# Multiplications into an unread bank at the heads of four expert stages

## What was changed

A helper issues n matmuls of 128x128 by 128x512: the identity as weights, the first 512 columns of X as the moving data, into a bank of PSUM that nothing reads before it is written again. It waits for nothing and signals nothing. A dense stage has ten ahead of the wait for its loads and two between the bias products and the first turn. A sparse stage has four ahead of its first block, four and eight ahead of the two counts, eight and five behind them, and five at the start of its second block.

```diff
+def keep_running(nc, k, bank, n):
+    for _ in range(n):
+        nc.tensor.matmul(bank, k.ident[:, :], k.X[:, 0:8, :].rearrange("p t c -> p (t c)"), start=True, stop=True)
...
+            keep_running(nc, k, gate_ps[:, :], 10)
             pe.wait_ge(small_loaded, 16 * N_SMALL)
             pe.wait_ge(raw_loaded, 32)
             for p in range(PAIRS):
...
             last.then_inc(biased, 1)
+            keep_running(nc, k, gate_ps[:, :], 2)
             pe.wait_ge(router_loaded, 16)
             turn(0)
             turn(1)
...
+            spare_ps = psi("spare_ps", [P, 512])
...
+                keep_running(nc, k, spare_ps[:, :], 4)
                 pe.wait_ge(router_loaded, 16)
                 pe.wait_ge(below_loaded, 16)
...
                         product(h, g)
+                    keep_running(nc, k, spare_ps[:, :], (4, 8)[h])
                     counts(h)
+                    keep_running(nc, k, spare_ps[:, :], (8, 5)[h])
...
+                keep_running(nc, k, up_ps[0][0][:, :], 5)
                 turn_x(0)
                 for b in range(SLOT_BLOCKS):
```

## The computation

```python
# blocks 0 and 1 ("dense" stages ffn0, ffn1): 8 experts, hidden 256, top 2
xn = (t - mean) * rsqrt(var + LN_EPS)
logits = x @ Wr + br                      # 8 experts
xe = xn[None] * ln_g[:, None] + ln_b[:, None]
h = gelu(einsum('end,edh->enh', xe, W1) + b1[:, None])
y = einsum('enh,ehd->end', h, W2) + b2[:, None]
out = (weights[:, :, None] * take_along_axis(y_tok, top_idx)).sum(1)

# blocks 2 and 3 ("sparse" stages ffn2, ffn3): 8 experts, hidden 682, top 2
h = silu(einsum('nc,ehc->neh', flat, w1)) * einsum('nc,ehc->neh', flat, w3)
y = einsum('neh,ech->nec', h, w2)
out = einsum('ne,nec->nc', gates, y)
t = t + out
```

## Where the time went without the edit

| What | Value |
|---|---|
| Measured | median 2137.9 us, 2129.09 to 2138.62 |
| Profiled execution | 2133.45 us, span 2131.6 us |
| Busy: TensorE, VectorE, ScalarE, GpSimd | 1499.5, 1203.9, 950.2, 593.4 us |
| Mean granted TensorE clock | 0.821 of full |
| Granted clock, 0 to 2131.6 us in slices of 20 us | 0.59 in 60:80, 0.50 in 520:540, 0.50 in 1160:1220, 0.50 in 1720:1780; 1.00 in the middle of each expert stage |
| Second dense stage | turns from 517.86 us, first up product at 537.79 us |
| Eight router products (L624) there | 1.73 us; in the first dense stage at 74.52 us 0.96 us |
| First count of the second part of ffn2 | starts 1210.86 us, the second count at 1212.30 us |
| GpSimd stores rows in ffn2 | from 1176.81 us; TensorE busy 9.42 of 20 us in 1340:1360 |

### Its profile

One profiled execution on the slowest core, in us unless ns is written; L12 is line 12 of the kernel. 1 busy time (PEld: TensorE's weight loads), 2 busy tenths in 40 slices (PEclk: granted clock), 3 DMA queues, 4 the chain that ended last, 5 costly groups with the idle time before them and its releaser, 6 DMA issues. The chain is left out here.

```text
span 2131.6 us, 55344 instructions
## 1 busy us (share of the span) xinstructions
PE 1499.5 (70%) x23457; PEld 1014.4 (48%) x23457; DVE 1203.9 (56%) x2418; ACT 950.2 (45%) x1715; POOL 593.4 (28%) x591
## 2 busy tenths in 40 slices
PE   2699995996899973212231389799926546989993
PEld 2433332445333333101011378689926535878893
DVE  5663335756543346668888655455564175545554
ACT  2466663432666653235213245455513343545552
POOL 0100000001000000000000677776434046777742
PEclk8699997997899985555555589999968757999997
DMA  1222220001222210000000155455456304645554
GB/s 43 67 68 71 79 71 22 1 0 31 71 74 70 78 47 0 0 0 0 0 0 4 39 180 173 146 173 177 148 139 141 70 24 144 171 145 176 176 168 157
DMA packets 109206, 178.36 MB, mean 84 GB/s; under 512 B 38074, under 2 KB 66490, under 8 KB 108450
## 3 DMA queue, kind: packets, MB, share of 16 engines
q1 hardware_dynamic: 91682, 156.85, 26.1%
q0 software_dynamic: 17280, 17.99, 2.6%
HBM read 150.06 MB, written 24.70 MB: 82 GB/s over the span
## 5 line engine op out<-in xcount | busy, mean ns | idle before, releaser
L1295 PE MATMUL ffn_up_ps<-ffn_turned,ffn_weights 64*64 64x256 f32 (+1 forms) x6816 | 450.2, 366 | 5.5 <-DMA ffn_weights<-in_ffn_weights 3.0
L1405 DVE TENSOR_TENSOR ffn_hidden<-ffn_silu,ffn_up_ps 128x512 f32<-128x512 f32 (+1 forms) x426 | 273.3, 643 | 309.3 <-ACT ffn_silu L1376 301.9
L892 POOL DMA_INDIRECT slots<-ffn_rows,ffn_slot x256 | 254.6, 995 | 534.0 <-DVE ffn_slot L1005 386.0
L746 ACT ACTIVATE ffn_hidden<-ffn_up_ps,ffn_b 128x512 f32<-128x512 f32 x512 | 310.1, 688 | 158.3 <-PE ffn_up_ps L638 158.1
L1376 ACT ACTIVATE ffn_silu<-ffn_up_ps 128x512 f32<-128x512 f32 (+1 forms) x426 | 239.2, 562 | 247.4 <-PE ffn_up_ps L1295 242.0
L1265 POOL DMA_INDIRECT results<-ffn_yout,ffn_xin x284 | 272.0, 958 | 148.3 <-DVE ffn_yout L1391 74.5
L1295 PEld LDWEIGHTS ffn_up_ps<-ffn_turned,ffn_weights 64*64 64x64 f32 x6816 | 286.0, 135 | 32.7 <-issue 9.2
L638 PE MATMUL ffn_up_ps<-ffn_T,ffn_up_w 64*64 64x512 f32 x2048 | 255.6, 603 | 5.5 <-ACT ffn_hidden L746 5.5
L662 PE MATMUL ffn_y_ps<-ffn_hidden,ffn_down 64*64 64x512 f32 x2048 | 252.0, 603 | 6.5 <-DVE ffn_gated L530 6.0
L1310 PE MATMUL ffn_y_ps<-ffn_hidden,ffn_weights 64*64 64x128 f32 x5680 | 219.3, 270 | 0.1
L1310 PEld LDWEIGHTS ffn_y_ps<-ffn_hidden,ffn_weights 64*64 64x64 f32 x5680 | 199.5, 133 | 20.2 <-issue 0.9
(11 more groups left out here) (415 smaller groups left out, 2102.6 us busy)
## 6 DMA issues: line engine op xcount, KB each, us to landing
ffn_weights<-in_ffn_weights SPq DMA_DIRECT2D x142, 544.0 KB
ffn_gates<-gate_rows SPq DMA_DIRECT2D x128, 256.0 KB
ffn_xin<-slots SPq DMA_DIRECT2D x142, 66.0 KB
sht_mix<-in_sht_weights SPq DMA_DIRECT2D x8, 1024.0 KB, 8.5
results<-ffn_yout,ffn_xin POOLq DMA_INDIRECT x284
slots<-ffn_rows,ffn_slot POOLq DMA_INDIRECT x256, 2.2
D<-results SPq DMA_DIRECT2D x16, 256.0 KB, 5.3
ffn_second<-results SPq DMA_DIRECT2D x16, 256.0 KB, 5.7
```

What stands on the lines that cost most here:

```text
L746: nc.scalar.activation(hidden[:, n % 2 * UNITS + j, :], up_ps[j][:, :], ACT.Gelu, bias=b1[:, bias_at:bias_at + 1], scale=1.0).then_inc(hid ...
L892: nc.gpsimd.indirect_dma_start(k.slots, bass.IndirectOffsetOnAxis(slot[c][:, tile:tile + 1], 0), rows[c][:, tile, :], None).then_inc(row_s ...
L1295: last = nc.tensor.matmul(up_ps[w][n % 2][out, at - first:at - first + width], weights[inputs, b % WEIGHTS, square * CH:(square + 1) * CH] ...
L1405: nc.vector.tensor_tensor(hidden[:, b % 2, first:end], silu[:, n % 2, 0:end - first], up_ps[1][n % 2][:, 0:end - first], ALU.mult).then_in ...
```

## Measured

New time over old: 0.9907, so faster.

The changed kernel took 2115.38 us (median, 2106.93 to 2118.16) against 2131.41 us (2126.45 to 2138.62) for the kernel before, timed anew beside it: a ratio of 0.9907, interval 0.9885 to 0.9929. By the ratio that is 20 us (15 to 25) or 0.9% faster; the two medians alone lie 16 us apart. The forecast was 4 us, 2133 us with a range from 2120: the direction was right, and the size was too small by a factor of four to five.

The account below looks back on a forecast made before the run. The span was taken to move only where a stage head sits on the chain: 2 us gained in the second dense stage, nothing in the first, 1 us per sparse stage, about 4 of 2137.9 us. Forecast 2133 us, range 2120 to 2143.

Parts of the forecast that it names:

- Some 5 us at the higher clock, since it did not last in the first dense stage: Second dense stage, turns and router products: eight products take 0.96 us high, 1.73 us low, so the high stretch saves 5 us.
- The first dense stage has its high stretch already, nothing gained: First dense stage: the clock rose by itself near 73 us, mostly gone in 76 to 80 us, so the gain is nothing.
- The two take 3.8 us in a gap of 0.97 us, a delay of 2.9 us: Second dense stage, ahead of the turns: two added multiplications at the lower clock outlast their gap, delaying by 2.9 us.
- The ten fit into the idle time and the clock has fallen again behind the one-column products: Dense head: ten fit into idle time before 64 one-column products, which leave TensorE nearly unloaded for 3.58 us; the clock falls.
- Each sparse stage 1 us, from faster counts: Sparse stages: VectorE waits 1.02 us for the counts; faster counts gain 1 us each, then GpSimd's row stores set the pace.
- The feared way to slower: Groups ahead of counts and turns run low, outlasting gaps by 2 to 3 us in four stages: about 2147 us; slower, 0.12.
- The way to clearly faster: Clock high through all turns and products: 9 and 6 us in dense stages, 3 us per sparse one, 2117 us; faster, 0.28.
- The sum: Whole kernel: second dense stage 2 us, first nothing, each sparse stage 1 us; about 4 us of 2137.9, forecast 2133 us.

## Review

### Why the prediction was wrong in its size and right in its direction

**The main cause.** The largest part of the gain that an experiment isolates, 9 us of about 20, comes from the two multiplications of 512 columns put directly ahead of the turns in each dense stage (the pair). They bring the granted clock to 1.00 in time for the eight groups of turns and router products (1.00 in 510 to 518 us with the whole change, 0.50 there with the ten alone), for which VectorE, the gate rows and their trip through memory wait. With the pair alone the kernel was 9 us faster (ratio 0.9956, 0.9937 to 0.9976), with only the ten at the stage's head it was not faster (0.9998, 0.9971 to 1.0024), and with both but only 16 columns in each no gain is clear of the noise (0.9986, 0.9962 to 1.001). Ten and pair together in the dense stages gave 15 us (0.9929), and the sparse stages' multiplications alone 5 us (0.9976, 1 to 9 us). In the traces the last router product came 29.5 to 30.1 us after the start of the stage in all six dense heads with the pair, and 29.7 to 38.0 us in the ten heads without. The pair makes an early rise sure that otherwise came in some executions and not in others: on average it takes 2.6 us off the first head and 7.1 us off the second, together 9.7 us, which fits the 9 us measured.

**"Some 5 us at the higher clock, since it did not last in the first dense stage": this is the step that failed.** The forecast took the length of the high stretch from the first dense stage of one trace of the kernel before, where it was under 4 us, and so put the saving at 5 us. With the pair the clock in the second dense stage rose at 509 us and fell at 519 us, some 10 us; the router products of a group took 0.96 us instead of 1.73 us in five of the eight groups. VectorE's wait for the last product went from 8.48 to 2.61 us, and the second dense stage became 10.2 us shorter, where 2 us had been forecast. The last product came 7.7 us sooner after the stage's start; the other 2.5 us lie behind it.

**"The first dense stage has its high stretch already, nothing gained": wrong, and from the same one trace.** There it had caught half of it. Of five traces without the pair this stage showed the last product once at 38.0 us, once at 34.6 us and three times at 29.7 to 30.0 us after its start. Their mean is 32.4 us against 29.8 us with the pair, so the stage gains some 2.6 us there on average. The 7.5 us by which the whole stage was shorter in the two traces first compared are partly luck: the trace of before was one of the slower ones. Where the rise came without the pair, it even lasted longer (past 120 us of the span, against 10 us with the pair), and the first result was weighed 43.2 to 43.8 us after the stage's start, against 44.1 to 45.6 us with the pair. The second stage gains 7.1 us at the last product in the mean (37.0 to 29.9 us). These means rest on three to five traces each.

**"The two take 3.8 us in a gap of 0.97 us, a delay of 2.9 us": the cost was right, and the delay, the other term of the sum, did not come.** In the second dense stage the pair took 3.68 us at the lower clock, 1.84 us each (the ten at the higher clock 0.88 us each), so the forecast that the clock falls ahead of it held. But behind the ten the clock was still high for the one-column products of the bias term, 2.03 us instead of 3.58 us, and the raw weights landed 1.6 us sooner after the stage's start. The turns began 17.62 us after it, before 17.54 us: no delay. With the pair alone, without the ten, it was 1.0 us.

**"The ten fit into the idle time and the clock has fallen again behind the one-column products": right.** Alone the ten brought nothing in the time. Together with the pair they go with dense stages that are 3 us shorter than with the pair alone, behind the last router product. That part was not forecast, and it is measured in one or two traces each. The low clock reached the up products with the pair alone (4.26 us for sixteen records against 2.81 us), which is some of it; some 1.6 us come with 16-column instructions too, at an unchanged clock of the turns (0.50). The rest is open.

**"Each sparse stage 1 us, from faster counts": right in the trace.** The first count of the second part of ffn2, the first sparse stage, took 0.81 us instead of 1.65 us, VectorE's wait of 1.02 us for the counts of chosen experts disappeared there, and both heads ended 1.0 us sooner with these multiplications alone. Most of the turns and all products of the second part stayed low: the eight multiplications ahead of them ended 6 us before the products could start, since ScalarE's copy was not ready, and the granted clock was back at 0.50 (1168 to 1172 us). The sparse part alone measured 1 to 9 us faster, of which its trace shows 2 in the heads and hardly any in the whole stages; how much reaches the end is open. The parts add up to the whole within their intervals: 15 us and 5 us against 20 us.

**The feared way to slower did not come.** The forecast priced groups that run low and outlast their gaps by 2 to 3 us in all four stages. In ffn2 only the eight ahead of the last count did: the count began 0.46 us behind the choice of the experts, before 0.06 us, and the faster counts paid for it. In ffn3, the second sparse stage, of the changed kernel it began 1.2 us behind it, and of the 1.0 us only 0.4 was left. The way to clearly faster, which the forecast gave at 2117 us with 9 and 6 us in the dense stages from a clock high through all turns and products, is close to what happened in those, 10.2 and 7.5 us by the traces; the 3 us that it put on each sparse stage is not shown.

**The sum.** 2137.9 us less 4 is 2134 us, and the forecast was written as 2133; it changes nothing here.

### What to carry to other kernels

Where a chain of small transposes and narrow products ends a wait on another engine, look at the granted clock of that stretch, not at TensorE's busy share, which was full at either clock (with the ten alone 8.00 of 8 us at 0.50 in 510 to 518 us, and 8.00 of 8 us at 0.98 in 73 to 81 us). Here two full-width multiplications right ahead of it, in time that TensorE mostly waited anyway, paid; ten of them 9 us earlier brought nothing by themselves, and narrow ones nothing that was clear of the noise. And before a trace's clock is used to price such a change, take more traces of the same kernel: the second one here already differed by 4.6 us in the first head.

### What the runs showed of the hardware that was not expected

- The clock that rose by itself among the turns and products lasted under 4 us in two heads (both of the kernel before) and, in the first dense stage of three other executions, from near 73 us to beyond 120 us of the span, on through the up products behind the head. Behind the pair it lasted 10 us in all six heads. The instructions of the head were the same in all of them: groups of four turns and eight narrow records.
- A busy TensorE can stay at the low clock. In the second dense stage of the kernel before it was shown busy for all 20 us from 518 to 538 us, with turns and narrow products, at a granted clock of 0.50. Twenty records of 16 columns took 2.80 us from 491.35 us on, and the clock fell within the same 5 us (0.71 in the mean); twenty records of 512 columns, in the kernel with the ten alone, kept it at 1.00 over the same 5 us and on to 503 us.
- In the second dense stage the raw weights arrived 11.3 to 11.5 us after the stage's start in all five traces with any added instruction in it, wide or narrow, and 12.7 to 13.0 us in the three without. No run asked why, and the last product did not move with it.
